# A graph network megakernel: score products moved from GpSimd to VectorE, five broadcast buffers, a regrouped ring

## What was changed

1. The score products move from GpSimd to DVE. ScalarE first copies the gathered attributes into `awk` with the attribute index outermost (`spread_att`), at places between its window copies; DVE then makes the products of two attributes at a time into a `prod` of half the size and reduces each half. GpSimd keeps only the gathers.
2. The broadcast rows of the lookups have five buffers and not two, and the DMA of piece j waits for the landing of piece j-2 and not of piece j-1. Three of the buffers lie in adjacency slots 1 and 2, so that ScalarE waits for the last lookup before it keeps the windows of chunk 1, and SyncE for two early stores.
3. The first ring has the layout of the second: four windows innermost, so that a stationary matrix is read with a step of 4 elements and not of 16. The compares of both rings have the same form.

```diff
-        slo_bc = [cut(adj32, 16800 + 2048 * i, 2048, f16) for i in range(2)]
+        slo_bc = [cut(adj32, at, 2048, f16) for at in (16800, 18848, 14752, 12704, 10656)]
-        prod = cut(adj32, 26432, 16 * P).rearrange("p (k r e) -> p k r e", r=WD, e=P)
+        prod = cut(adj32, 26432, 8 * P).rearrange("p (k r e) -> p k r e", r=WD, e=P)
+        awk = cut(adj32, 27456, 4 * P).rearrange("p (k e) -> p k e", e=P)
-        ring1 = [cut(adj32, 28672 + 1024 * i, 1024, f16).rearrange("p (c s) -> p c s", s=BATCH) for i in range(2)]
+        ring1 = [cut(adj32, 28672 + 1024 * i, 1024, f16).rearrange("p (i c u) -> p i c u", c=P, u=4) for i in range(2)]
 GpSimd
-                for q in range(CH):
-                    pool.wait_ge(aw_in[q % 2], 16 * (q // 2 + 1))
-                    pool.wait_ge(md_ready, q + 1)
-                    if q:
-                        pool.wait_ge(esw_ready, q)
-                    v = aw[q % 2][0:PA, :].rearrange("p (e k) -> p k e", k=4).unsqueeze(2).broadcast_to((PA, 4, WD, P))
-                    G.tensor_tensor(prod[0:PA, :, :, :], md[0:PA, :, :].unsqueeze(1).broadcast_to((PA, 4, WD, P)), v,
-                                    ALU.mult).then_inc(prod_ready, 1)
-                    if q + 2 < CH:
-                        pool.wait_ge(prod_ready, q + 1)
-                        window_dinv(q + 2)
-                        window_att(q + 2)
+                for q in range(2, CH):
+                    pool.wait_ge(md_ready, q - 1)
+                    window_dinv(q)
+                    pool.wait_ge(awk_ready, q - 1)
+                    window_att(q)
 SyncE
                 def broadcast_low(j):
+                    if j >= BCAST:
+                        sp.wait_ge(sel_ready, 2 * (j - BCAST + 1))
                     if j >= 2:
-                        sp.wait_ge(sel_ready, 2 * (j - 1))
-                    sp.dma_start(slo_bc[j % 2], ...).then_inc(sel_in, 16)
-                    if j + 1 < PIECES:
-                        sp.wait_ge(sel_in, 16 * (j + 1))
+                        sp.wait_ge(sel_in[j % 2], 16 * (j // 2))
+                    sp.dma_start(slo_bc[j % BCAST], ...).then_inc(sel_in[j % 2], 16)
 ScalarE
+                def spread_att(q):
+                    act.wait_ge(aw_in[q % 2], 16 * (q // 2 + 1))
+                    if q:
+                        act.wait_ge(prod_ready, 2 * q)
+                    A.activation(awk[0:PA, :, :], aw[q % 2][0:PA, :].rearrange("p (e k) -> p k e", k=4), ACT.Copy).then_inc(awk_ready, 1)
+                act.wait_ge(sel_used, 2 * PIECES)
                 for k in range(NBAT):
                     keep_windows(1, k)
+                    if k == 2:
+                        spread_att(0)
                 ...
+                        if q == 2 and k == 0:
+                            spread_att(1)
                         if q == 2 and k == 3:
                             es_high(1, 1, S_ES / S_TAB)
+                            spread_att(2)
+                        if q == 3 and k == 1:
+                            spread_att(3)
+                        if q == 3 and k >= 4:
+                            spread_att(k)
 DVE
-                    V.tensor_tensor(ring1[m % 2], iot_rep, slom[:, w0:w0 + BATCH].unsqueeze(1).broadcast_to((P, P, BATCH)), ALU.is_equal)
-                    V.tensor_tensor(ring2[m % 2], ...same form as below..., ALU.is_equal).then_inc(ring_ready, 1)
+                    for to, vals, n in ((ring1[m % 2], slom, P), (ring2[m % 2], key2, HC)):
+                        last = V.tensor_tensor(to, iot_rep[:, 0:n, 0:4].unsqueeze(1).broadcast_to((P, 4, n, 4)),
+                                               vals[:, w0:w0 + BATCH].rearrange("p (i u) -> p i u", u=4).unsqueeze(2).broadcast_to((P, 4, n, 4)),
+                                               ALU.is_equal)
+                    last.then_inc(ring_ready, 1)
                 def es_sum(q):
-                    dve.wait_ge(prod_ready, q + 1)
-                    V.tensor_reduce(esw[q]..., prod[0:PA, :, :, :], AX.X, ALU.add).then_inc(esw_ready, 1)
+                    dve.wait_ge(awk_ready, q + 1)
+                    dve.wait_ge(md_ready, q + 1)
+                    for i in range(2):
+                        V.tensor_tensor(prod[0:PA, :, :, :], md[0:PA, :, :].unsqueeze(1).broadcast_to((PA, 2, WD, P)),
+                                        awk[0:PA, 2 * i:2 * i + 2, :].unsqueeze(2).broadcast_to((PA, 2, WD, P)), ALU.mult).then_inc(prod_ready, 1)
+                        dve.wait_ge(prod_ready, 2 * q + i + 1)
+                        last = V.tensor_reduce(esw[q][0:PA, 8 * i:8 * i + 8]..., prod[0:PA, :, :, :], AX.X, ALU.add)
+                        if i == 0:
+                            last.then_inc(esw_half, 1)
+                            dve.wait_ge(esw_half, q + 1)
+                    last.then_inc(esw_ready, 1)
                 ring(1, 3)
+                ring(1, 4)
                 es_mask(0)
-                ring(1, 4)
+                es_sum(0)
                 ring(1, 5)
-                es_sum(0)
                 es_mask(1)
 TensorE
-                            last = T.matmul(win_bank(n)[:, u * HC:(u + 1) * HC], ring1[m % 2][:, :, 4 * i + u],
+                            last = T.matmul(win_bank(n)[:, u * HC:(u + 1) * HC], ring1[m % 2][:, i, :, u],
                                             ring2[m % 2][:, i, :, u], start=True, stop=True)
-                    low_t = slo_bc[j % 2].rearrange("q (p e) -> q p e", e=PIECE)
+                    low_t = slo_bc[j % BCAST].rearrange("q (p e) -> q p e", e=PIECE)
```

More of the change, by code:

```diff
@@ L40 @@
 HALF = 16
+BCAST = 5
 GBLK = 6
@@ L277, in build @@
         dinv = Dinv("all")
[L279 to L282, removed]
+        (ring_ready, win_done, win_kept, onehot_ready, sel_ready, sel_used, dnv_ready, dnv_stored, md_ready,
+         prod_ready, awk_ready, esw_half, esw_ready, esw_stored, es_in, es_hi, es_lo, lut_step) = sems(
+             "ring_ready win_done win_kept onehot_ready sel_ready sel_used dnv_ready dnv_stored md_ready "
+             "prod_ready awk_ready esw_half esw_ready esw_stored es_in es_hi es_lo lut_step")
         adj_stored = sems("adj_stored0 adj_stored1 adj_stored2 adj_stored3")
         aw_in = sems("aw_in0 aw_in1")
+        sel_in = sems("sel_in0 sel_in1")
         dw_in = sems("dw_in0 dw_in1")
@@ L572, in broadcast_low @@
                 def broadcast_low(j):
+                    if j >= BCAST:
+                        sp.wait_ge(sel_ready, 2 * (j - BCAST + 1))
                     if j >= 2:
-                        sp.wait_ge(sel_ready, 2 * (j - 1))
-                    sp.dma_start(slo_bc[j % 2], flat(slo_row, j * P * PIECE, [[0, P], [1, P * PIECE]])).then_inc(sel_in, 16)
-                    if j + 1 < PIECES:
-                        sp.wait_ge(sel_in, 16 * (j + 1))
+                        sp.wait_ge(sel_in[j % 2], 16 * (j // 2))
+                    sp.dma_start(slo_bc[j % BCAST], flat(slo_row, j * P * PIECE, [[0, P], [1, P * PIECE]])).then_inc(sel_in[j % 2], 16)
                 broadcast_low(0)
@@ L586, in _ @@
                 load_w(1, 0, 0)
+                sp.wait_ge(key_stored, 48)
+                sp.wait_ge(deg_stored, 16)
                 for j in range(2, PIECES):
                     broadcast_low(j)
-                sp.wait_ge(att_parts, 32)
+                    if j == BCAST:
+                        sp.wait_ge(att_parts, 32)
+                for j in (PIECES - 2, PIECES - 1):
+                    sp.wait_ge(sel_in[j % 2], 16 * (j // 2 + 1))
                 load_bc(dinv)
@@ L1219, in ring @@
                     w0 = q * WQ + k * BATCH
-                    V.tensor_tensor(ring1[m % 2], iot_rep, slom[:, w0:w0 + BATCH].unsqueeze(1).broadcast_to((P, P, BATCH)), ALU.is_equal)
-                    V.tensor_tensor(ring2[m % 2], iot_rep[:, 0:HC, 0:4].unsqueeze(1).broadcast_to((P, 4, HC, 4)),
-                                    key2[:, w0:w0 + BATCH].rearrange("p (i u) -> p i u", u=4).unsqueeze(2).broadcast_to((P, 4, HC, 4)),
-                                    ALU.is_equal).then_inc(ring_ready, 1)
+                    for to, vals, n in ((ring1[m % 2], slom, P), (ring2[m % 2], key2, HC)):
[3 more added lines that the diff above has]
+                    last.then_inc(ring_ready, 1)
                 def onehots(j):
-                    dve.wait_ge(sel_in, 16 * (j + 1))
-                    V.tensor_scalar(slo_bc[j % 2], slo_bc[j % 2], pidx[:, 0:1], None, ALU.is_equal).then_inc(onehot_ready, 1)
+                    dve.wait_ge(sel_in[j % 2], 16 * (j // 2 + 1))
+                    V.tensor_scalar(slo_bc[j % BCAST], slo_bc[j % BCAST], pidx[:, 0:1], None, ALU.is_equal).then_inc(onehot_ready, 1)
                     step(V.tensor_tensor(oh_hi[j % 2], shi_h[:, j * PIECE:(j + 1) * PIECE].unsqueeze(2).broadcast_to((P, PIECE, NB)),
@@ L1246, in es_mask @@
                     dve.wait_ge(dw_in[q % 2], 16 * (q // 2 + 1))
-                    if q:
-                        dve.wait_ge(prod_ready, q)
```

(11 more changed lines are left out.)

## The program it belongs to

```python
deg  = segment_sum(ones, col, n)
dinv = where(deg > 0, deg ** -0.5, 0.0)
norm = dinv[row] * dinv[col]
for l in range(5):
    edge_fea = concat([edge_attr[:, 3:] @ ew1[l], edge_attr[:, 0:3] @ ew2[l]], -1)
    msg = norm[:, None] * (h[row] + edge_fea)
    agg = segment_sum(msg, col, n)
    h = relu(concat([h, agg], 1) @ mlp_w[l] + mlp_b[l])
    ...batch norm, relu...
# then layers of the form  x = layernorm(x + A-products and small matmuls of x)
```

## Baseline

| | |
|---|---|
| time, median of 3 runs | 1748.19 us (1741.96 to 1748.4) |
| the profiled execution's own time, its span | 1745.01 us, 1743.2 us |
| PE (TensorE) busy | 1609.3 us, 92% of the span |
| DVE busy | 855.3 us, 49% |
| ACT (ScalarE) busy | 412.8 us, 24% |
| POOL (GpSimd) busy | 118.0 us, 7% |
| chain that ended last | PE 82%, DVE 10%, ACT 3%, DMA 2%, issue 2% |

### Its profile

One profiled execution on the slowest core, in us unless ns is written; L12 is line 12 of the kernel. 1 busy time (PEld: TensorE's weight loads), 2 busy tenths in 40 slices (PEclk: granted clock), 3 DMA queues, 4 the chain that ended last, 5 costly groups with the idle time before them and its releaser, 6 DMA issues.

```text
span 1743.2 us, 23618 instructions
## 1 busy us (share of the span) xinstructions
PE 1609.3 (92%) x10003; PEld 951.6 (55%) x10003; DVE 855.3 (49%) x1666; ACT 412.8 (24%) x874; POOL 118.0 (7%) x116
## 2 busy tenths in 40 slices
PE   4767887998999999989999999789999999999997
PEld 3666554765555555555555555445555555555553
DVE  7876889556677862163116211653432223434332
ACT  2500333444210420041004100642221111222111
POOL 1000445000000000000000000000001111000000
PEclk8855988999999999999999999999999999999999
DMA  7544043436144216433442446736444444466600
GB/s 173 224 155 189 16 146 112 162 133 211 46 155 143 66 63 236 143 100 100 148 142 85 145 127 141 159 73 145 143 135 141 143 142 137 126 134 137 156 28 23
DMA packets 351335, 225.98 MB, mean 130 GB/s; under 512 B 174898, under 2 KB 347597, under 8 KB 349430
## 3 DMA queue, kind: packets, MB, share of 16 engines
q1 hardware_dynamic: 350214, 221.98, 42.1%
q0 software_dynamic: 1008, 2.41, 0.5%
HBM read 150.08 MB, written 34.16 MB: 106 GB/s over the span
## 4 chain that ended last, share of the span: by engine, by line
PE 82%; DVE 10%; ACT 3%; DMA 2%; issue 2%; POOL 0%; DVEq 0%; ACTq 0%; SPq 0%
PE ps L1566 65%; PE ps L1583 5%; PE ps L1550 4%; PE ps L1861 4%; PE ps L1713 4%; PE ps L1726 2%; DMA adj<-slo_row 2%; DVE adj L1220 1%; DVE adj L1221 1%; ACT adj L875 1%; DVE adj L1004 1%; ACT adj L885 1%; DVE dop L997 1%; DVE adj L1059 1%; DVE work L945 0%
## 5 line engine op out<-in xcount | busy, mean ns | idle before, releaser
L1566 PE MATMUL ps<-adj,work 128*128 128x448 f16 x4900 | 978.4, 355 | 7.0 <-DVE work L945 4.2
L1566 PEld LDWEIGHTS ps<-adj,work 128*128 128x128 f16 x4900 | 481.7, 99 | 428.3 <-issue 12.1
L1566 PE MATMUL ps<-adj 128*128 128x448 f16 x1400 | 267.5, 353 | 0.0
L1566 PEld LDWEIGHTS ps<-adj 128*128 128x128 f16 x1400 | 136.8, 98 | 126.0 <-issue 0.4
L1004 DVE TENSOR_TENSOR adj<-ps,adj 128x448 f32<-128x448 f32 x70 | 43.4, 620 | 322.5 <-PE ps L1566 322.4
L730 ACT ACTIVATE adj<-adj,fcol 128x448 f32<-128x448 f32 x70 | 46.3, 667 | 492.0 <-DVE adj L1007 491.9
L945 DVE SCALAR_TENSOR_TENSOR work<-ps,work 128x448 f16<-128x448 f32 (+3 forms) x75 | 43.1, 613 | 243.7 <-ACT work L920 240.6
L795 ACT ACTIVATE adj<-ps 128x400 f16<-128x400 f32 x196 | 93.1, 501 | 212.8 <-PE ps L1713 212.8
L1713 PE MATMUL ps<-adj 128*128 128x100 f16 x784 | 99.5, 274 | 23.0 <-DVE adj L1221 14.5
L1713 PEld LDWEIGHTS ps<-adj 128*128 128x128 f16 x784 | 85.3, 148 | 49.4 <-DVE adj L1221 17.9
L1550 PE MATMUL ps<-adj,work 128*128 128x256 f16 (+1 forms) x702 | 91.9, 283 | 16.6 <-DVE work L990 16.4
(11 more groups left out here) (164 smaller groups left out, 1062.8 us busy)
## 6 DMA issues: line engine op xcount, KB each, us to landing
adj<-adj_dram SPq DMA_DIRECT2D x42, 2800.0 KB, 10.4
adj_dram<-adj SPq DMA_DIRECT2D x7, 2800.0 KB, 10.9
adj<-slo_row SPq DMA_DIRECT2D x13, 1024.0 KB, 4.6
att_table<-adj SPq DMA_DIRECT2D x2, 3328.0 KB, 14.5
adj<-in_x SPq DMA_DIRECT2D x8, 640.0 KB, 8.9
adj<-in_L_gnn_mlp_w SPq DMA_DIRECT2D x10, 256.0 KB, 8.3
key_table<-adj SPq DMA_DIRECT2D x1, 1664.0 KB
dnv_table<-adj SPq DMA_DIRECT2D x1, 1664.0 KB
```

The source lines that it names most:

```text
L1566: last = T.matmul(acc[g % 2][h], part[:, a, b, h * P:(h + 1) * P], slot(g)[:, b, :], start=(b == 0 and a == 0), stop=ends)
```

## On the chip

New time over old: 0.9934, so faster.

| | before | after |
|---|---|---|
| time, median | 1746.71 us (1741.96 to 1748.4, 6 runs) | 1734.87 us (1732.87 to 1736.44, 6 runs) |
| ratio after to before | | 0.9934, 95% interval 0.992 to 0.9948 |
| span of the profiled execution | 1743.2 us | 1733.7 us |
| DVE busy, POOL busy | 855.3, 118.0 us | 839.9, 76.4 us |

The kernel is faster by 11.8 us, not by the 30 us forecast. The two traces put the difference in two stretches: a gain in the lookups, and a loss in chunks 0 to 2.

A forecast was written before the change was run, and what follows sets the result against it. DVE was taken as the limit in the stretch from 85 to about 300 us, with TensorE full behind it and shifting as a whole. 1748 - 15 (lookups) - 14 (chunks 0 to 2) = 1719, taken as 1718 us, between 1700 and 1735.

The forecast's parts named there:

- Lookups: Lookup stage: five broadcast buffers let DVE set the pace at under 5 us a piece, gaining 15 of 16.2 us idle.
- GpSimd and DVE: Chunks 0 to 2: GpSimd's seven products slow DVE's ring compares; without them DVE gets some 30 us back.
- The products on DVE: Chunks 0 to 2: DVE pays 16 us for seven chunks of products and some 3 us of waits between halves.
- Chunks 0 to 2: Stage where DVE makes the rings and is the limit: net 11 to 14 us of DVE time gained.
- the end: Kernel's end time: 14 us earlier from DVE's net gain in chunks 0 to 2 plus a little idle behind GpSimd's latency.
- ScalarE's seven copies: Copies of gathered attributes on ScalarE, called small, with no term in the sum.
- the slower case: Each of the seven sums waits for ScalarE's spread, TensorE standing about 8 us: 56 lost, 29 saved, about 1775 us; slower 0.04.
- The regrouped ring: First ring's new layout: as many elements, DVE's cost stays; faster weight loads on TensorE left open, nothing counted.

## Afterwards

### Why the forecast missed by more than half

**What decided the outcome.** The change gained 17 us in the lookups and lost 6 us in chunks 0 to 2, because DVE stood 18.2 us for the copies of attributes that ScalarE makes in its list behind its copies of window results. TensorE's wait for rings grew from 14.5 to 25.0 us, 16.4 us of it behind the three longest of DVE's waits. With only those copies placed earlier, the kernel took 1714.92 us and not 1734.87 us, and TensorE's wait for rings fell to 10.6 us.

**Lookups: right.** The forecast took 15 us of DVE's 16.2 us of idle time, for DMAs that had only two buffers. The stage shrank by 17.1 us (the first block of chunk 0 at 151.29 and not 168.36 us), a piece takes 4.6 us, and with the five buffers alone the kernel took 1729.48 us against 1744.34 us, 14.9 us less.

**GpSimd and DVE: the mechanism was right.** The forecast said that GpSimd's seven products of 7.16 us hold up DVE's ring compares, and that some 30 us come back. Without them the first ring's compare takes 1223 ns and not 1868 ns, and the second's takes 986 ns and not 1331 ns. Over the 31 compares of each ring that the trace before has from 85 to 335 us (1806 and 1331 ns on average there) that is 29 us. One more operation, which the forecast did not name, came back too: the scaling of 4x448 sums on DVE took 5.72 us once, under the last product, and 0.39 us in the kernel after. The Trainium skill, in "SBUF — State Buffer", section "SBUF: two separate sides", says that GpSimd and VectorE share a pair of ports under an exclusive lock, which a VectorE operation with two SBUF inputs wants too when the GpSimd operation reads SBUF, and that the loser "fully blocks". The trace before agrees. Its timeline has, of GpSimd's and of DVE's rows:

```profile
259.28 6.59 POOL L398 TENSOR_TENSOR adj<-adj 112x2048 f32<-112x2048 f32 x1 [16.51 <-DVE adj L1250]
...
271.89 7.43 POOL L398 TENSOR_TENSOR adj<-adj 112x2048 f32<-112x2048 f32 x1 [2.33 <-DVE adj L1250]
...
260.32 6.39 DVE L1221 TENSOR_TENSOR adj<-adj 128x1600 f16<-128x1600 f16 x1
...
271.67 1.21 DVE L1220 TENSOR_TENSOR adj<-adj 128x2048 f16<-128x2048 f16 x1
272.81 0.98 DVE L1221 TENSOR_TENSOR adj<-adj 128x1600 f16<-128x1600 f16 x1
275.02 5.39 DVE L1220 TENSOR_TENSOR adj<-adj 128x2048 f16<-128x2048 f16 x1 [1.23 <-PE ps L1713]
```

A ring compare that began one microsecond into a product lasted 6.39 us. Two that DVE ran back to back from just ahead of the next product took their usual 1.21 and 0.98 us; that product then lasted 7.43 us, where the shortest took 5.64 us, and held up the compare behind. So the blocking is seen both ways.

**The products on DVE: priced about right.** Forecast 16 us and 3 us of waits between halves; measured 17.1 us for 14 halves, about a microsecond of idle inside the sums, and 1.2 us more for the reduces (17.1 us in halves, 15.9 us before).

**Chunks 0 to 2: the step that failed.** The forecast credited the end with 14 us: 11 to 14 us of DVE time net, and a little for the latency of GpSimd. It called ScalarE's seven copies small and put nothing into the sum for waiting on them. They are small (1.13 us each), but DVE waited 18.2 us for them. Measured, the stage grew from 125.4 to 131.5 us (from the first to the fourth `lin_product`, the group of 12 matmuls that TensorE has once in each chunk). The credit itself was sized well: with the copies earlier the stage took 113.1 us, and the whole kernel 14.6 us less than with the five buffers alone (1714.92 against 1729.48 us; the regrouped ring is in this, too). The term that was missing is the wait, worth 20.0 us with all that followed from it. Nor was DVE always the limit, as the forecast had it: in the stretch that it read, 172 to 330 us of the trace before, DVE itself idled 28.9 us, nearly all of it for TensorE's windows. The forecast had seen that the sum of chunk 4 waits for a copy behind the windows of the ring just built, and had priced it well (about 8 us; TensorE stood 8.7 us), but put it into the slower case and not into the sum. And it was not one wait: DVE's sums of attributes for chunks 3, 4 and 5 waited 4.5, 8.2 and 4.2 us, and TensorE stood 5.0, 8.7 and 2.7 us for the rings behind them. Moving the products alone made the kernel 8.3 us slower. GpSimd's products cost DVE some 30 us of stretched work, but in the trace before DVE waits neither for them nor for ScalarE in this stage. In the kernel after it waits for ScalarE, which itself follows TensorE's windows; the change traded the one for the other.

**What the waits cost beyond themselves.** The earlier copies gave 20.0 us where TensorE's waits ahead of windows fell by 15.2 us (30.0 to 14.8). The stage shrank by 18.4 us, and the other 3.2 us of it match the clock: after the 8.7 us stop the next groups of four block matmuls took 1.5 us each and not 0.76. Summed over the stage, the blocks at half clock took 9.2 us more than at full clock in the change as it was, and 5.8 us more with the copies earlier. Of the 1.6 us between 18.4 and 20.0 us one lies ahead of the stage, which starts at 158.16 and not 159.20 us; the rest is no more than the spread of such runs.

**The regrouped ring: right to count nothing.** Weight loads of the windows became shorter (118 ns and not 148 ns), but the new layout alone moved the time by 1.1 us, with an interval that holds no change.

**The slower case** (all seven sums waiting 8 us, 1775 us) was too dark: the sums of chunks 0, 1 and 6 did not wait at all and that of chunk 2 waited 1.3 us, as their copies were done, or nearly, when DVE came to them.

### What to carry to other kernels

When work is moved to the engine that sets the pace, price the waits it brings along with its busy time: for each new wait, ask where the releasing instruction stands in the other engine's list, and what that engine in turn waits for there. A preparing copy belongs as early as its input and its buffer allow, and never behind work that consumes what the waiting engine has yet to make. If a change of several parts gives less than forecast, run the parts alone: here one part alone was worth more than the whole.

### What the runs showed of the hardware

- ScalarE's spread (its copy of the gathered attributes) of 112x512 f32, which reads with a step of four elements, took 1.13 us; its Relu of 128x448 f32 on line 731, which reads element after element, takes 0.67 us. The elements are 1.14 times as many, the time 1.7 times. The two differ in function too, and whether the step is the reason was not tried on its own.
- With a step of 4 f16 elements (8 bytes) in place of 16 (32 bytes), the weight load of a window's matmul takes 118 ns on average and not 148 ns. The matmul itself took 269 to 270 ns and not 274 ns, and the time did not move: four windows still took 0.53 to 0.54 us in the timeline.
- A stop of TensorE can be followed by half clock: in the kernel with the earlier spreads, after 2.10 us of idle up to 249 us a group of four block matmuls took 1.67 us and not 0.94 us. Not every stop is: after 1.90 us of idle up to 175 us in the same kernel, and after 2.45 us up to 174 us in the kernel with the five buffers alone, such a group kept its 0.94 us. Behind the stops of 3.8 to 8.7 us in chunks 0 to 2, in the change as it was and with the spreads earlier, the clock fell each time. Clock and waits are thus not independent terms.
